# Chunked scans on eight cores: decay spans from constant masks on TensorE, first visits added on chip

**Trace summary.** One profiled execution on the slowest core, in us unless ns is written; L12 is line 12 of the kernel. 1 busy time (PEld: TensorE's weight loads), 2 busy tenths in 40 slices (PEclk: granted clock), 3 DMA queues, 4 the chain that ended last, 5 costly groups with the idle time before them and its releaser, 6 DMA issues. The chain is left out here.

```text
span 1151.7 us, 32487 instructions; the slowest of 8 cores (1132.8 to 1151.7 us)
## 1 busy us (share of the span) xinstructions
PE 947.4 (82%) x13046; PEld 834.8 (72%) x13046; DVE 722.6 (63%) x1345; ACT 516.0 (45%) x1251; POOL 613.1 (53%) x530
## 2 busy tenths in 40 slices
PE   2399995989968978998628999988999999980777
PEld 1377774979968845877627998877899888880555
DVE  2523220012137629789957899776899989983995
ACT  2144442534433226778733444433454444441554
POOL 2400000000014046745319997986999999993893
PEclk9999997989888978999777899887999999995899
DMA  8266787788511001353676356676654444418993
GB/s 189 84 180 191 183 199 195 199 216 212 141 44 47 1 32 52 117 179 110 179 215 167 105 140 181 154 223 170 173 140 135 128 129 131 125 49 184 241 261 94
DMA packets 139942, 169.72 MB, mean 147 GB/s; under 512 B 52465, under 2 KB 123409, under 8 KB 137858
## 3 DMA queue, kind: packets, MB, share of 16 engines
q1 hardware_dynamic: 138934, 155.15, 51.1%
q10 hardware_dynamic: 860, 12.51, 4.1%
HBM read 106.89 MB, written 67.95 MB: 152 GB/s over the span
## 5 line engine op out<-in xcount | busy, mean ns | idle before, releaser
L1538 ACT ACTIVATE sc_e<-sc_ps_diff 128x672 f32<-128x672 f32 x112 | 81.9, 731 | 233.3 <-PE sc_ps_diff L1453 233.3
L1490 PEld LDWEIGHTS sc_ps_yd<-sc_xdt,sc_m 64*56 64x56 f32 x5376 | 164.5, 132 | 16.0 <-issue 9.9
L1490 PE MATMUL sc_ps_yd<-sc_xdt,sc_m 64*56 64x32 f32 x5376 | 162.2, 215 | 9.4 <-issue 9.2
L1404 POOL TENSOR_TENSOR sc_w_high<-sc_u,sc_masks 128x672 fp32r<-128x672 f32 x112 | 147.7, 1319 | 14.2 <-PE sc_ps_diff L1453 11.7
L1404 POOL TENSOR_TENSOR sc_w_low<-sc_u,sc_masks 128x672 fp32r<-128x672 f32 x112 | 147.7, 1319 | 0.0
L108 POOL TENSOR_TENSOR mo_gl<-space,mo_gh 96x1344 fp32r<-96x1344 f32 x1 | 4.4, 4412 | 229.8 <-ACT mo_gh L705 229.8
L663 DVE TENSOR_TENSOR space<-tp_ps_tp,space 96x448 f32<-96x448 f32 x42 | 23.3, 613 | 136.9 <-PE tp_ps_tp L618 136.4
L1592 DVE TENSOR_TENSOR sc_m<-sc_e,sc_ps_misc 128x672 f32<-128x672 f32 x112 | 95.1, 849 | 20.8 <-ACT sc_e L1538 20.7
L1453 PE MATMUL sc_ps_diff<-sc_w_high,sc_later_r 128*128 128x336 f32 x224 | 85.8, 387 | 18.9 <-POOL sc_w_low L1404 18.8
L653 ACT COPY tp_o<-tp_ps_op 56x896 f32<-56x896 f32 x36 | 59.4, 1651 | 88.8 <-PE tp_ps_op L608 88.8
L1414 POOL TENSOR_TENSOR sc_kept<-sc_state,sc_ecum 128x384 f32<-128x384 f32 x112 | 94.9, 848 | 2.7 <-DVE sc_state L1607 2.5
(11 more groups left out here) (225 smaller groups left out, 2604.4 us busy)
## 6 DMA issues: line engine op xcount, KB each, us to landing
so_y<-y SPq DMA_DIRECT2D x56, 336.0 KB, 13.2
sc_u<-u SPq DMA_DIRECT2D x56, 224.0 KB
sc_u<-u SPq DMA_DIRECT2D x112, 112.0 KB
y<-sc_y SPq DMA_DIRECT2D x56, 168.0 KB
y<-sc_y SPq DMA_DIRECT2D x112, 84.0 KB
u<-space SPq DMA_DIRECT2D x16, 448.0 KB, 5.8
toeplitz<-tables SPq DMA_DIRECT2D x56, 126.0 KB
gated_w<-pr_xo SPq DMA_DIRECT2D x56, 126.0 KB
```

Of the source, the lines that this page charges most:

```text
L1404: ins = pool.tensor_tensor(part[P][:], per_head(record(n, r), SIDE), seen.unsqueeze(1).to_broadcast([128, HEADS, SIDE]), ALU.mult)
L1490: ins = pe.matmul(yd_ps[half * HALF:half * HALF + SIDE, cols], m_[P][rows, h], xdt[P][rows, cols], start=True, stop=True)
L1538: act.activation(e[P][:].rearrange("p (t h) q -> p t (h q)", t=2), diff_ps[:, :, 0:HH * SIDE], ACT.Exp).then_inc(e_ready[P], 1)
```

**Old kernel.**

| | before |
|---|---|
| time, median of 3 runs | 1151.61 us (1151.53 to 1160.9) |
| profiled execution: own time; span of its slowest core | 1153.48 us; 1151.7 us |
| spans of the 8 cores | 1132.8 to 1151.7 us |
| busy over the span | PE 82%, PEld 72%, VectorE 63%, ScalarE 45%, GpSimd 53% |
| first scan matmul; last scan matmuls begin | 604.9 us; 1036.6 us |
| first matmul of the last stage | 1063.1 us |
| queues of memory traffic | 169.72 MB, mean 147 GB/s |

**Task.**

```python
dt = softplus(dts + dt_bias)                       # per token, direction and head
dA = dt * A;  Acum = cumsum(dA within a chunk)
Lmat = where(tril, exp(Acum[q] - Acum[s]), 0)      # decay between two tokens of a chunk
xdt = x * dt
Y_diag = einsum('bcqhn,bcshn,bchqs,bcshp->bcqhp', C, B, Lmat, xdt)
states = einsum('bcqhn,bchq,bcqhp->bchpn', B, exp(Acum[-1] - Acum), xdt)
S_next = exp(Acum[-1]) * S + states
Y_off  = einsum('bcqhn,bchpn,bchq->bcqhp', C, S, exp(Acum))
ys = Y_diag + Y_off + xs * D
y = ys[0] + ys[2] reversed + unT(ys[1]) + unT(ys[3] reversed)
y = layernorm(y) * g + b;  y = y * gelu(z);  out = y @ out_proj.T
```

**Change tried.**

- Records. `scan_inputs` writes four values per head (dt, dA, and dA's first and second rest) instead of five and padding.
- Spans. The constant `span_masks` (bf16: 4 masks for the sums and 56 for the spans, one per query token q) are loaded once, in `mixer_out`. In a group of four units ScalarE copies the upper halves of dA and its rests into `rates` (128 x 3 x 4 x 12, bf16). TensorE then multiplies each of the 56 span masks (128x128) with the three pieces of 48 columns, in slices of seven q, and ScalarE takes the exponential of a slice (128x336, read in another order) into `e`. The cumulative sums are made in the same way once per group. The mask's rows 56 and 120 carry a large negative number, so that tokens not seen get exp = 0 and the scores need no mask of their own.
- Engines. GpSimd no longer makes masked rates; it makes x*dt and its scaling to the chunk's end, which VectorE made before. VectorE keeps the weighing of scores, the fade, the state and the result.
- Two visits. Each chunk of a pair is visited once by the forward and once by the backward scan. Units of the first half of the chunks store their results in `first` arrays (for pair 0 with the skip term added on GpSimd); in the second half `first` is loaded again and GpSimd adds it ahead of the result, so that each pair leaves one array. The middle batch passes its results by a copy on chip.
- Buffers. Four buffers of loaded chunks instead of three.
- Last stage. Two arrays are read; GpSimd makes the one sum that is left.

```diff
-REC = 5
-RW = 64
+REC = 4
+RW = REC * HEADS
@@ scans, GpSimd
-            def steps(n):
-                for part, r in ((w_high, DA_HIGH), (w_low, DA_LOW)):
-                    ins = pool.tensor_tensor(part[P][:], per_head(record(n, r), SIDE), seen..., ALU.mult)
+            def step_in(n):
+                done(pool, yd_ready, n - PAIRS)
+                pool.tensor_tensor(heads(xdt[P][:]), heads(buffer(u, n)[:, 0:DI]), steps, ALU.mult).then_inc(xdt_ready[P], 1)
+            def to_end(n):
+                pool.tensor_tensor(xdd[P]..., halves(xdt[P]), to_the_end, ALU.mult).then_inc(xdd_ready[P], 1)
...
+            def add_skip(n):
+                pool.tensor_tensor(skip[:], buffer(u, n)[:, 0:DI], ds[:, 0], ALU.mult).then_inc(skipped, 1)
+                done(pool, toff_ready, n)
+                pool.tensor_tensor(toff[P][:], toff[P][:], skip[:], ALU.add).then_inc(added[P], 1)
+            def add_first(n):
+                done(pool, toff_ready, n)
+                pool.tensor_tensor(toff[P][:], toff[P][:], first[P][batch % 2][:, c % 2], ALU.add).then_inc(added[P], 1)
             for n in range(UNITS):
                 keep(n)
-                if n + 2 < UNITS:
-                    steps(n + 2)
-                if n in range(SKIP_AT, ...): ahead.skip_group(pool, ...)
+                if n + 1 < UNITS:
+                    step_in(n + 1)
+                    to_end(n + 1)
+                if c >= SECOND:
+                    add_first(n)
+                elif P == 0:
+                    add_skip(n)
@@ scans, TensorE
-                for at, mask in ((UPTO, upto_b), (ALL, forward_b), (ALL + 1, backward_b), (LATER, later_b)):
-                    for r in (DA_HIGH, DA_REST, DA_REST2):
-                        ins = pe.matmul(misc_ps[P]..., mask[:], upper_half(record(n, r)), ...)
-            def spans(n):
-                for half in range(2):
-                    for part in (w_high, w_low):
-                        ins = pe.matmul(diff_ps[:, half, 0:HH * SIDE], later_r[:], part[P]..., ...)
+            def sums(g):
+                for kind in range(SUMS):
+                    for r in range(PIECES):
+                        ins = pe.matmul(cum_ps[:, kind * GH:(kind + 1) * GH], span_masks.sums(kind), rates[g % 2][:, r]..., ...)
+            def spans(t):
+                g = t // SLICES
+                after(pe, e_ready, t - 1)
+                for at in range(SLICE):
+                    for r in range(PIECES):
+                        ins = pe.matmul(diff_ps[:, t % 2, at * GH:(at + 1) * GH], span_masks.spans(t % SLICES * SLICE + at), rates[g % 2][:, r]..., ...)
             for n in range(UNITS):
                 if n + 1 < UNITS:
                     scores(n + 1)
-                    spans(n + 1)
+                for t in slices_of(n):          # two slices for each unit
+                    spans(t)
+                if n % GROUP == 1 and n // GROUP + 1 < NG:
+                    sums(n // GROUP + 1)
@@ scans, VectorE
             for n in range(UNITS):
                 if n:
                     result(n - 1)               # now also waits for added
                 if n + 1 < UNITS:
-                    mask_scores(n + 1)
-                    step_in(n + 1)
-                    to_end(n + 1)
                     weigh(n + 1)
                 fade(n)
                 next_state(n)
@@ scan_out
-                for pair, sem in (ROWS, rows_in), (COLUMNS, columns_in):
-                    for k in pair:
-                        sp.dma_start(ys[s][k][:], at_tokens(y_drams[k], n)).then_inc(sem[s], 16)
+                for t, dram in zip(ys[s], y_drams):
+                    sp.dma_start(t[:], at_tokens(dram, n)).then_inc(loaded[s], 16)
@@ scan_out, GpSimd
-                for at, k in enumerate(ROWS):
-                    pool.tensor_tensor(mine, mine, ys[s][k][:], ALU.add).then_inc(part_sum, 1)
+                pool.tensor_tensor(acc[n % NACC][:], *(t[:] for t in ys[n % NBUF]), ALU.add).then_inc(sum_all, 1)
@@ scan_out, VectorE
             for n in range(N):
                 moments(n)
-                if n + 1 < N:
-                    sum_columns(n + 1)
                 scales(n)
-                if n + 1 < N:
-                    sum_rest(n + 1)
```

More of the change, by code:

```diff
@@ L44 @@
 BC = NDIR * 2 * NS
-REC = 5
-DT, DA_HIGH, DA_LOW, DA_REST, DA_REST2 = range(REC)
-RW = 64
+REC = 4
+DT, DA, DA_REST, DA_REST2 = range(REC)
+PIECES = REC - DA
+RW = REC * HEADS
 WAYS = 2
@@ L1160, in decays @@
             def decays(m):
-                ln, ser, raw = (mine(b, m) for b in (sp_["ln"], sp_["ser"], sp_["raw"]))
+                ln, ser = (mine(b, m) for b in (sp_["ln"], sp_["ser"]))
                 field = lambda r: records(m)[:, :, :, r * HEADS:(r + 1) * HEADS]
-                dve.tensor_tensor(raw, ln, ser, ALU.add).then_inc(raw_ready, 1)
-                dve.wait_ge(raw_ready, m * 3 + 1)
                 if m >= PAIRS - IN_IMAGE:
@@ L1201, in _, with __init__, load, sums @@
                         low_u(n + 1, k)
+SUMS = 4
+UPTO, FORWARD, BACKWARD, LATER = range(SUMS)
+class SpanMasks:
+    def __init__(self, S):
+        self.packed = S.sb("span_masks", [128, (SUMS + SIDE) * 128 // 2])
+        self.loaded = S.sem("span_masks_in")
+        self.masks = self.packed[:].bitcast(BF16)
+    def load(self, eng, a):
+        eng.dma_start(self.packed[:], a["span_masks"][:]).then_inc(self.loaded, 16)
+    def sums(self, kind):
+        return self.masks[:, kind * 128:(kind + 1) * 128]
+    def spans(self, q):
+        return self.sums(SUMS + q)
 class ScanOutInputs:
@@ L1209, in __init__ @@
         self.z = sb("z", [128, IK, TOKENS])
-        self.skip = sb("skip", [TOK, NB * GB, DI])
         self.ng, self.nb, self.wo = sb("ng", [128, IK]), sb("nb", [128, IK]), sb("wo", [128, IK, C])
     def stage(self, S):
[L1215 to L1219, removed]
+        self.constant_in, self.z_in = S.sem("oi_constant_in"), S.sem("oi_z_in")
@@ L1221, in load_constants, with load_block @@
     def load_constants(self, eng, a):
-        for t, d in ((self.each, a["ds"][0].partition_broadcast(TOK)), (self.ng[:], a["ng"][:]), (self.nb[:], a["nb"][:]), (self.wo[:], a["w_out"][:])):
-            eng.dma_start(t, d).then_inc(self.constant_in, 16)
-    def load_block(self, eng, n, z_dram, u_dram):
+        for t, d in ((self.ng, a["ng"]), (self.nb, a["nb"]), (self.wo, a["w_out"])):
+            eng.dma_start(t[:], d[:]).then_inc(self.constant_in, 16)
+    def load_block(self, eng, n, z_dram):
@@ L1235, in wait_loads @@
         eng.wait_ge(self.z_in, NB * 16)
[L1237 to L1248, removed]
@@ L1251, in scans @@
-def scans(nc, a, ident, z_dram, u_dram, bc_dram, y_drams, ahead):
+def scans(nc, a, ident, span_masks, z_dram, u_dram, bc_dram, first_drams, y_drams, ahead):
     with ExitStack() as ctx:
@@ L1258, in scans @@
         PAIRS = 2
-        HALF = 64
+        HALF = HALF_ROWS
         NBATCH = SIDE // 2
-        NBUF = 3
+        NBUF = 4
         UNITS = SIDE * PAIRS
[L1263 to L1267, removed]
+        GROUP = 2 * PAIRS
+        NG = UNITS // GROUP
         u = [S.sb2(f"u{P}", [128, 2, UW], NBUF) for P in range(PAIRS)]
@@ L1273, in scans @@
         state, kept = S.sb2("state", [128, 2, HALF_DI]), S.sb2("kept", [128, 2, HALF_DI])
-        w_high, w_low = (S.sb2(n, [128, HEADS, SIDE], dtype=F32R) for n in ("w_high", "w_low"))
         xdt, toff = (S.sb2(n, [128, DI]) for n in ("xdt", "toff"))
         xdd = S.sb2("xdd", [128, 2, HALF_DI])
-        e, m_ = (S.sb2(n, [128, HEADS, SIDE]) for n in ("e", "m"))
+        rates = S.sb2("rates", [128, PIECES, GROUP, HEADS], dtype=BF16)
+        e = S.sb2("e", [128, GROUP, HEADS, SIDE])
+        m_ = S.sb2("m", [128, HEADS, SIDE])
         AHEAD = 4
         bct = S.sb2("bct", [128, 2, 128], AHEAD)
[L1280 to L1283, removed]
+        ecum = S.sb2("ecum", [128, SUMS, GROUP, HEADS])
+        y, first = ([S.sb2(f"{n}{P}", [128, 2, DI]) for P in range(PAIRS)] for n in ("y", "first"))
+        ds, skip = S.sb("ds", [128, NDIR, DI]), S.sb("skip", [128, DI])
+        MIDDLE = NBATCH // 2 - 1
+        SECOND = SIDE // 2
+        SLICE = 7
+        SLICES = SIDE // SLICE
+        LEAD = SLICES + 2
+        GH = GROUP * HEADS
         diff_ps = S.ps("diff", [128, 2, 512])
+        cum_ps = S.ps("cum", [128, 512])
         misc_ps = [S.ps(f"misc{P}", [128, 512]) for P in range(PAIRS)]
@@ L1315, in buffer, with decay @@
             return t[P][c // 2 % NBUF][:, c % 2]
[L1317 to L1320, removed]
+        def decay(n, kind):
+            return ecum[n // GROUP % 2][:, kind, n % GROUP]
         def wait_loaded(eng, n):
@@ L1330, in done, with additions, stores_ahead, wait_stored @@
                 eng.wait_ge(sems[P], c + 1)
+        def additions(n):
+            P, c = unit(n)
+            return c + 1 if P == 0 else max(c + 1 - SECOND, 0)
+        def stores_ahead(batch):
+            return len([b for b in range(batch % 2, batch, 2) if b != MIDDLE])
```

(142 more changed lines are left out.)

219 lines of the change are left out of this document (86 added, 133 removed).

**Outcome.** New time over old: 1.0064, so slower.

Over 21 runs each, the changed kernel takes 1161.16 us (median, 1154.15 to 1192.57), the kernel before 1153.33 us (1145.97 to 1184.32). The ratio is 1.0064, 95% interval 1.0046 to 1.0082: 0.6% slower. The forecast was 1101 us. In the profiled execution of after (1160.87 us) the cores 0 to 3 ran disturbed, two of them in the last stage; single rows of after are therefore from core 4, of the other half of the chip.

The account below looks back on a forecast made before the run. The prediction took GpSimd to bound the scans before and TensorE after, with TensorE's 65 us as the last stage's floor. 1151.6 us less 12 in the scans and 38 after them gave 1101 us, range 1070 to 1130.

Parts of the forecast that it names:

- GpSimd set the pace before, and the change takes it off: Steady scans: GpSimd, busy all 120 us at 3.63 us a unit, sets the pace; the change brings it to 3.1 to 3.4.
- TensorE's work sets the pace after, at 3.7 us a unit: Scans: TensorE's 3.36 us a unit loses 0.73 and 0.3, gains 1.4 for span matmuls at 31 ns: 3.7 at worst.
- The scans fall by 12 us to about 420 us: Scans: less waiting for GpSimd and fewer skip-term loads take 12 us off 432 us, the middle copy included.
- The way to slower that was named, a span matmul with a fresh mask that costs 55 ns: Scans: 55 ns instead of 31 for each span matmul adds 121 us, giving 1222 us; chance of slower 0.03.
- 38 us saved after the scans: Last stage: 96 to about 66 us, TensorE's 65 us as floor, and the first block some 8 us sooner: 38 us.
- The wait for the first block of the last stage: Start of the last stage: its first block arrives some 8 us sooner, counted within the 38 us saved.

**Why the prediction was wrong.**

The forecast was 1101 us, 12 us off the scans and 38 us off what follows them; the changed kernel takes 1161.16 us, 1.0064 of the kernel before (1.0046 to 1.0082). The main cause of the miss: in the scans TensorE runs out of instructions. It stops for 43.6 us on a core (9.3 before), nearly always at the end of a block of 256 of its instructions, until the next packet of 16384 bytes, which holds 256 more, is there. With one matmul a mask of 178 columns in place of three of 48, which leaves TensorE's working time as it is (3.45 us for a unit without a wait, 3.46 in the changed kernel) and takes 56 of 234 instructions off a unit, the stops are 0.9 us, the scans last 414.6 instead of 460.7 us, and the kernel takes 1109.29 us.

- **GpSimd set the pace before, and the change takes it off** was right: it was busy in every microsecond of a steady stretch before and in 99 of 120 us after, and TensorE's wait for it is gone. Its new operations cost 0.84 us as priced, and 1.0 us where they add; with the kept state its four operations take 3.4 us a unit, as foreseen (3.1 to 3.4). But the relief was small: before, TensorE ran two units of three in the steady stretch back to back in 3.36 us and waited for GpSimd 0.8 us in the third. All of its waits for others sum to 21.3 us before and 5.1 after.
- **TensorE's work sets the pace after, at 3.7 us a unit,** was right as to the engine, and the price was even too high: 25.5 ns for a span matmul and not 31. A unit without a wait lasts 3.46 us, with 0.3 us for the sums once in four, where 3.7 us were foreseen.
- **The scans fall by 12 us to about 420 us** failed. The step took TensorE's pace as the sum of its work, with no term for the supply of its instructions. They went from 175 to 234 a unit. A block of 256 then lasts 3.8 us without a stop; the packet with the next block starts 1.1 to 2.6 us after the block's beginning, and TensorE can go on 2.2 to 3.1 us after the packet's start. In the kernel before a block lasted 4.4 us or more, 5.2 us in the median, and the stops were rare. The scans took 460.7 us instead of 426.6: 34 us more for stops, 16 us less for waits on others, and 16 us more for the rest, as TensorE's unit without a wait grew from 3.36 us to 3.46, with the sums once in four on top. Without the 43.6 us they would be at 417.
- **The way to slower that was named, a span matmul with a fresh mask that costs 55 ns,** had the right engine and stretch and the wrong cost: a pair of load and matmul took 25.5 ns.
- **38 us saved after the scans** was mis-sized: 27 us. The wait for the first block of the last stage fell by 7 us, as foreseen (8). The rest was read from a stretch of 96 us at the end of the kernel before, down to TensorE's 65 us of work in it. But the first 7 of the 96 us were that same wait, counted twice; from the stage's first matmul to the end it was 87.1 us, and is 66.5.
- Another cause that the trace of the changed kernel suggests, the GpSimd addition for which VectorE waits 45 us in 360, is not the main one: with additions of one column instead of 384 the kernel takes 1155.63 us, 1.0026 of before (0.9996 to 1.0056), 5.5 us less than the changed kernel, where the fewer instructions take off some 50.

The sum closes to a few us: 34 us more in the scans, 27 us less behind them, and scans that begin 2 us sooner (603.4 us on the mean core, 605.4 before) make 5 us slower on the mean core, where the medians of the slowest core differ by 8 us. Part of the stops is due to data traffic: with u and the first-visit arrays loaded and stored in 32 channels only, and no instruction less, they fall to 19.0 us a core and the kernel takes 1128.58 us. How the other part splits between the packet's own latency and the remaining traffic was not tried; in that run, right after a stop, the next packet still started 1.6 us after TensorE resumed and TensorE went on 2.5 us after that (medians), 4.1 us for a block of 3.8.

**What to carry to other kernels.**

Count instructions as a load of their own. Where TensorE's stream is many short matmuls with a weight load each, work out how long 256 of its instructions last without a stop. Here a block of 3.8 us had 43.6 us of stops in the scans, 4.2 us had 18.1, 4.7 us had 5.6 and 5.0 us had 0.9, and less data traffic made them fewer at equal instructions (19.0 us at 3.8). In a trace they look like waits put down to "issue" that strike in the middle of runs of equal instructions. Fewer and wider matmuls take them away even at equal TensorE time. But the runs with wider matmuls leave the three pieces of the rates unadded, so that they show the cost of the instructions and are not a kernel to use; a form that adds the pieces with fewer instructions was not tried.

**What the runs showed of the hardware.**

- TensorE stopped at the ends of blocks of 256 instructions, and the more so the shorter a block lasted. A block lasts 256 times the unit's time without a wait, over the unit's instructions:

| instructions a unit | unit without a wait | block of 256 | stops a core |
|---|---|---|---|
| 234 | 3.46 us | 3.8 us | 43.6 us |
| 206 | 3.36 us | 4.2 us | 18.1 us |
| 178 | 3.24 us | 4.7 us | 5.6 us |
| 178 | 3.45 us | 5.0 us | 0.9 us |

- A bf16 matmul with a fresh 128x128 mask started the next one after 25.5 ns at 48 columns, 63 ns at 144 and 78 ns at 178, at the full granted clock. The Trainium skill, TensorE: Matmul & The Clock Gate, section Back-to-back issue gap, has about 25 ns up to 64 columns and N/2.4 + 2.5 ns for a single matmul: 62.5 and 76.7 ns for the two wide ones. The trace agrees with these, though each of its matmuls has a weight load. For such pairs the same section has about 81 ns at 128 columns; here 144 columns took 63 ns, and the measurement decides.
- In the kernel before, the granted clock of TensorE fell to the lower level for a while in the scans, 1.2 GHz instead of 2.4. On core 4 TensorE stopped for 1.60 us, until 716.66 us; the granted clock was 1.00 until 718 us and 0.50 from 718.5 to 730 us. The eight matmuls at 719.30 took 0.86 us where the same at 713.77 took 0.51:

```profile
713.77 0.51 PE L1478 MATMUL sc_ps_os<-sc_xdd,sc_bz 64*64 64x192 f32 x8
...
716.66 0.65 PE L1490 MATMUL sc_ps_yd<-sc_xdt,sc_m 64*56 64x32 f32 x17 [1.60 <-issue]
...
719.30 0.86 PE L1478 MATMUL sc_ps_os<-sc_xdd,sc_bz 64*64 64x192 f32 x8
```

  The mean granted clock in the scans was 0.945 of 2.4 GHz before and 0.975 after, though the stops were far longer in sum after. Why it was lower before was not tried.
